# Product order, weight buffers, token layout and reuse of stored sums in a two-level Strassen-Winograd transformer layer

## The diff under test

The products of a step run in the order 5, 7, 1, 6, 4 (5, 1, 7, 6, 4 in the second FFN). The buffer of each weight block comes from a table that `slots` computes: it takes the buffer whose present block is used up first. The joining of the products moves: block C22 is finished after product 6 and C21 after product 4. The activations are laid out in 512-token chunks, so a block of the residual or of the gate is moved by one DMA with runs twice as long. The second FFN has the same weights as the first, so it loads the stored S2 instead of c, forms S1 = S2 + a and S3 = d - S2, makes product 6 straight from the loaded S2, and stores no S2.

```diff
@@ -30,15 +30,36 @@
 
 
 class Proj:
-    def __init__(self, name, J, kind, ln, scale=1.0):
+    def __init__(self, name, J, kind, ln, scale=1.0, again=None):
         self.name, self.J, self.kind, self.ln, self.scale = name, J, kind, ln, scale
+
+
+        self.again = again
+        self.s2name = again or name
+
+
+def slots(projs):
+
+    last = {"c": 7, "d": 4, "a": 1, "s1": 6, "b": 2, "s": 3}
+    busy = [(-1, None, None)] * NRAW
+    for q, p in enumerate(projs):
+        for b, j in p.loads:
+            k = min(range(NRAW), key=lambda i: busy[i][0])
+            p.slot[(b, j)] = k
+            p.before[(b, j)] = busy[k][1:]
+            prev = busy[k]
+            n = 1 if prev[1] is None else prev[1].nth[prev[2]] + 1
+            p.nth[(b, j)] = n
+            busy[k] = (10000 * q + p.at[(last[b], j)].s, p, (b, j))
+    return [(b[1].nth[b[2]]) for b in busy]
 
...
     projs = [Proj("w12A", 16, "gate", True), Proj("w3A", 8, "res", False, 0.5),
              Proj("qkv", 12, "qkv", True), Proj("wo", 8, "res", False, 1.0),
-             Proj("w12C", 16, "gate", True), Proj("w3C", 8, "res", False, 0.5)]
-    n = dict(mm=0, ev=0, S=0, L=0, Z=0, U=0, F=0, a1=0, a2=0, raw=0, k=0, pst=32, s2=0)
+             Proj("w12C", 16, "gate", True, again="w12A"),
+             Proj("w3C", 8, "res", False, 0.5, again="w3A")]
...
         for j in range(p.J):
-            order = (1, 5, 4, 6, 7) if j == 0 else ((5, 1, 7, 4, 6) if j == p.J - 1
-                                                   else (5, 1, 6, 4, 7))
+            if j == 0:
+                order = (1, 5, 7, 6, 4)
+            elif p.again:
+                order = (5, 1, 7, 6, 4)
+            else:
+                order = (5, 7, 1, 6, 4)
...
+        third = "s1" if p.again else "c"
         for j in range(p.J):
-            for b in (("a", "c", "d") if j == 0 else ("c", "d", "a")):
+            for b in (("a", third, "d") if j == 0 else (third, "d", "a") if not p.again
+                      else (third, "a", "d")):
                 p.loads.append((b, j))
         for j in range(p.J):
             p.loads.append(("b", j))
...
             if u.i == 6:
-                names = [("U2", j), ("U4", j)]
-                if j == p.J - 1:
-                    names += [("U3", j), ("C22", j), ("C21", j)]
-            elif u.i == 7 and j != p.J - 1:
-                names = [("U3", j), ("C22", j), ("C21", j)]
+                names = [("U2", j), ("U4", j), ("U3", j), ("C22", j)]
+            elif u.i == 4:
+                names = [("C21", j)]
...
-            last6 = u.i == 6 and j == p.J - 1
-            if (u.i == 7 and j != p.J - 1) or last6:
-                names = [("C22", 1, 1, (ZB5A, ZB5B)[j % 2]), ("C21", 1, 0, ZB4)]
+            if u.i == 6:
+                names = [("C22", 1, 1, (ZB5A, ZB5B)[j % 2])]
+            elif u.i == 4:
+                names = [("C21", 1, 0, ZB4)]
...
 
         def sub(k, i):
-            return xs[k][:, 2048 * i:2048 * i + 2048]
+
+            if i < 3:
+                return xs[k][:, 2048 * i:2048 * i + 2048].rearrange("p (c n) -> p c n", c=8)
+            kq, t = (i - 3) // 2, (i - 3) % 2
+            return xs[k][:, 6144 + 4096 * kq:10240 + 4096 * kq].rearrange(
+                "p (c t n) -> p c t n", c=8, t=2)[:, :, t]
 
         def block4(k):
             return xs[k][:, 0:8192] if k in (0, 4) else xs[k][:, 6144:14336]
 
+        def chunks(k):
+
+            return block4(k).rearrange("p (k c n) -> p k c n", k=2, c=8)
+
         def mov(u, name):
 
             i = {"A": 4, "B": 3, "C": 6, "D": 5, "T1": 0, "T2": 1, "T3": 3, "T4": 2}[name]
...
@@ -360,14 +394,17 @@
         def wsrc_of(p, u):
 
             j = u.j
-            if u.i in (5, 6):
+            if u.i == 5 or u.i == (7 if p.again else 6):
                 return wsum
-            key = {1: ("a", j), 4: ("d", j), 7: ("c", j), 2: ("b", j), 3: ("s", j)}[u.i]
-            return raw[p.raw[key] % NRAW]
+            key = {1: ("a", j), 4: ("d", j), 6: ("s1", j), 7: ("c", j), 2: ("b", j),
+                   3: ("s", j)}[u.i]
+            return rawb(p, key)
+
+        def rawb(p, key):
+            return raw[p.slot[key]]
 
         def raw_wait(e, p, key):
-            n = p.raw[key]
-            e.wait_ge(wr[n % NRAW], 16 * (n // NRAW + 1))
+            e.wait_ge(wr[p.slot[key]], 16 * p.nth[key])
...
                 sy.wait_ge(dev, 8 * (tq + 1))
                 for kh in range(2):
                     sy.dma_start(
-                        out=xn["wo"][kh, T].rearrange("p (k t n) -> p k t n", k=2, t=2)[:, :, tt],
+                        out=xn["wo"][kh, T].rearrange("p (k t n) -> p k t n", k=16, t=2)[:, :, tt],
                         in_=xs[(0, 4)[tq % 2]][:, 4096 * kh:4096 * kh + 4096].rearrange(
-                            "p (k n) -> p k n", k=2)
+                            "p (k n) -> p k n", k=16)
                     ).then_inc(aost[tq % 2], 16)
 
 
             def raw_load(g, n):
                 p, (b, j) = loads[n]
-                m = n - NRAW
-                if m >= 0:
-                    q, (c, i) = loads[m]
+                q, before = p.before[(b, j)]
+                if q is not None:
+
+                    c, i = before
                     if c == "c":
                         g.wait_ge(mm, q.at[(7, i)].mm1)
+                    elif c == "s1":
+                        g.wait_ge(mm, q.at[(6, i)].mm1)
+                        g.wait_ge(dS, q.at[(7, i)].S)
                     elif c == "d":
                         g.wait_ge(mm, q.at[(4, i)].mm1)
                     elif c == "a":
                         g.wait_ge(mm, q.at[(1, i)].mm1)
                         g.wait_ge(dS, q.at[(7, i)].S)
-                        g.wait_ge(dS, q.at[(6, i)].S)
+                        if not q.again:
+                            g.wait_ge(dS, q.at[(6, i)].S)
                     elif c == "b":
                         g.wait_ge(mm, q.at[(2, i)].mm1)
                         g.wait_ge(dS, q.at[(3, i)].S)
                     else:
                         g.wait_ge(mm, q.at[(3, i)].mm1)
-                if b == "s":
-                    if j == 0:
+                dst, done = raw[p.slot[(b, j)]][:, :], wr[p.slot[(b, j)]]
+                if b in ("s", "s1"):
+                    if j == 0 and not p.again:
                         g.wait_ge(s2st, 16 * p.ns2)
-                    g.dma_start(out=raw[n % NRAW][:, :], in_=s2d[p.name][j]
-                                ).then_inc(wr[n % NRAW], 16)
+                    g.dma_start(out=dst, in_=s2d[p.s2name][j]).then_inc(done, 16)
                 else:
-                    g.dma_start(out=raw[n % NRAW][:, :], in_=wsrc[p.name][j, blkno[b]]
-                                ).then_inc(wr[n % NRAW], 16)
+                    g.dma_start(out=dst, in_=wsrc[p.name][j, blkno[b]]).then_inc(done, 16)
 
             @blk.gpsimd
...
-                                    sy.dma_start(
-                                        out=rbuf(b.r)[:, 512 * e:512 * e + 512].rearrange(
-                                            "p (t c) -> p t c", t=2),
-                                        in_=ressrc[p.name][b.h, b.T].rearrange(
-                                            "p (k t c n) -> p k t c n", k=2, t=2, c=8)[:, e, :, b.j]
-                                    ).then_inc(rld[b.r], 16)
+                                sy.dma_start(
+                                    out=rbuf(b.r).rearrange("p (k n) -> p k n", k=2),
+                                    in_=ressrc[p.name][b.h, b.T].rearrange(
+                                        "p (k c n) -> p k c n", k=2, c=8)[:, :, b.j]
+                                ).then_inc(rld[b.r], 16)
 
                         if u is not None and s >= 1 and v.g == 1 and v.j == p.J - 1:
                             if v.i == 5:
...
                                          ).then_inc(zst[ZB1], 16)
-                        if u is not None and u.i == 6:
...
+                                        "p (k c n) -> p k c n", k=2, c=8)[:, b.j % 2, b.j // 2],
+                                    in_=gbuf(b, 2)
                                 ).then_inc(yst[b.y], 16)
                         else:
                             for b in p.by.get(s - 2, []):
                                 sy.wait_ge(dF, b.F)
-                                for e in range(2):
-                                    sy.dma_start(
-                                        out=resdst[p.name][b.h, b.T].rearrange(
-                                            "p (k t c n) -> p k t c n", k=2, t=2, c=8)[:, e, :, b.j],
-                                        in_=rbuf(b.r)[:, 512 * e:512 * e + 512].rearrange(
-                                            "p (t c) -> p t c", t=2)
-                                    ).then_inc(rst[b.r], 16)
+                                sy.dma_start(
+                                    out=resdst[p.name][b.h, b.T].rearrange(
```

(155 more changed lines are left out.)

8 lines of the change are left out of this document (removed).

## The program it belongs to

```python
def _L0_attn_ref(hidden_states, Wq, Wk, Wv, Wo):      # H = 32, KV = 8, D = 128
    ...
    q = (hidden_states @ Wq).reshape(B, S, H, D)
    k = (hidden_states @ Wk).reshape(B, S, KV, D)
    v = (hidden_states @ Wv).reshape(B, S, KV, D)
    ...
    scores = jnp.einsum('bshd,bstd->bsht', q, k) / scale
    attn = jax.nn.softmax(scores, axis=-1)
    out = jnp.einsum('bsht,bstd->bshd', attn, v).reshape(B, S, HS)
    return out @ Wo

def _L0_ffn_ref(x, w12, b12, w3, b3):                 # M = K = 4096
    x12 = jnp.einsum('bsk,mk->bsm', x, w12) + b12
    x1, x2 = jnp.split(x12, 2, axis=-1)
    x4 = jax.nn.silu(x1) * x2
    return jnp.einsum('bsm,nm->bsn', x4, w3) + b3

x = x + 0.5 * _L0_ffn_ref(_layernorm(x, axis=-1), w12, b12, w3, b3)
x = x + _L0_attn_ref(_layernorm(x, axis=-1), Wq, Wk, Wv, Wo)
x = x + 0.5 * _L0_ffn_ref(_layernorm(x, axis=-1), w12, b12, w3, b3)
```

## Baseline

| | before |
|---|---|
| time, median of 3 runs | 4391.95 us (4380.57 to 4450.34) |
| profiled execution: its own time | 4389.57 us |
| its span, slowest core | 4388.0 us |
| TensorE matmul busy | 3422.2 us, 78% |
| TensorE weight load busy | 2445.4 us, 56% |
| VectorE busy | 2555.0 us, 58% |
| ScalarE busy | 1493.0 us, 34% |
| granted TensorE clock, cores | 0.884 to 0.890 |
| DMA moved by the core | 743 MB, 169 GB/s |
| chain that ended last | TensorE 52%, DMA 27%, VectorE 10%, issue 5%, ScalarE 4% |

### Profiler output for the unedited kernel

One profiled execution on the slowest core, in us unless ns is written; L12 is line 12 of the kernel. 1 busy time (PEld: TensorE's weight loads), 2 busy tenths in 40 slices (PEclk: granted clock), 3 DMA queues, 4 the chain that ended last, 5 costly groups with the idle time before them and its releaser, 6 DMA issues.

```text
span 4388.0 us, 71415 instructions; the slowest of 8 cores (4364.9 to 4388.0 us)
## 1 busy us (share of the span) xinstructions
PE 3422.2 (78%) x25248; PEld 2445.4 (56%) x25248; DVE 2555.0 (58%) x3004; ACT 1493.0 (34%) x3299; POOL 206.7 (5%) x424
## 2 busy tenths in 40 slices
PE   4688888984887738989874588773889988958977
PEld 2455665773555515666664355561666666846656
DVE  3655556766455666555655554566655557766566
ACT  3233333552333522222333133341333334523334
POOL 0000000000000000000001000000000000000000
PEclk8799999997998968999775799896999999978988
DMA  8355556894567984666885456797555558867788
GB/s 145 88 129 135 137 137 169 204 210 148 139 165 204 228 198 109 145 142 163 206 209 180 151 141 171 198 242 175 131 136 135 132 131 215 221 169 174 184 236 239
DMA packets 273307, 743.00 MB, mean 169 GB/s; under 512 B 22336, under 2 KB 177984, under 8 KB 214848
## 3 DMA queue, kind: packets, MB, share of 16 engines
q0 software_dynamic: 51264, 381.80, 44.1%
q1 hardware_dynamic: 221696, 356.63, 23.8%
HBM read 841.21 MB, written 207.62 MB: 239 GB/s over the span
## 4 chain that ended last, share of the span: by engine, by line
PE 52%; DMA 27%; DVE 10%; issue 5%; ACT 4%; SPq 1%; DVEq 0%; ACTq 0%; another core or an unknown queue 0%; POOL 0%; POOLq 0%
PE bk L771 31%; PE bk L870 19%; DMA raw<-w 7%; DMA xs<-x 4%; DMA raw<-wqkv 2%; DMA raw<-wo 1%; DMA xs<-xin 1%; DMA xs<-qd 1%; ACT fin L1045 1%; DMA xs<-xn_w3C 1%; DVE raw L1113 1%; DMA xn_w3A<-fin 1%; DVE xs L1168 1%; DVE xs L1170 1%; DVE xs L1208 1%
## 5 line engine op out<-in xcount | busy, mean ns | idle before, releaser
L870 PE MATMUL bk<-xs,raw 128*128 128x512 f16 x4352 | 1050.1, 403 | 344.9 <-DMA raw<-w 146.2
L870 PEld LDWEIGHTS bk<-xs,raw 128*128 128x128 f16 x4352 | 442.9, 103 | 912.6 <-issue 481.1
L771 PE MATMUL bk<-xs,wlb 128*128 128x256 f16 x5440 | 698.1, 284 | 88.2 <-ACT e1b L1008 88.1
L771 PE MATMUL bk<-xs,wla 128*128 128x256 f16 x5440 | 684.1, 280 | 104.4 <-ACT e1a L1008 104.4
L771 PE MATMUL bk<-xs,raw 128*128 128x256 f16 x4896 | 625.0, 279 | 59.8 <-DVE wlb L1082 50.6
L771 PEld LDWEIGHTS bk<-xs,wlb 128*128 128x128 f16 x5440 | 549.6, 102 | 191.0 <-issue 105.1
L771 PEld LDWEIGHTS bk<-xs,wla 128*128 128x128 f16 x5440 | 542.6, 100 | 200.5 <-issue 120.3
L771 PE MATMUL bk<-xs,wsum 128*128 128x256 f16 x3264 | 420.6, 281 | 256.4 <-DVE xs L1173 151.3
L771 PEld LDWEIGHTS bk<-xs,raw 128*128 128x128 f16 x4896 | 489.7, 100 | 142.3 <-issue 62.6
L771 PEld LDWEIGHTS bk<-xs,wsum 128*128 128x128 f16 x3264 | 326.5, 100 | 322.5 <-issue 264.3
L1107 DVE TENSOR_TENSOR raw<-raw 128x4096 f16<-128x4096 f16 x68 | 155.8, 2292 | 567.3 <-PE bk L771 531.5
(11 more groups left out here) (118 smaller groups left out, 3409.9 us busy)
## 6 DMA issues: line engine op xcount, KB each, us to landing
raw<-w POOLq DMA_DIRECT2D x192, 1024.0 KB, 12.1
raw<-wqkv POOLq DMA_DIRECT2D x48, 1024.0 KB, 12.5
raw<-wo POOLq DMA_DIRECT2D x32, 1024.0 KB, 13.3
s_w12A<-wsum SPq DMA_DIRECT2D x16, 1024.0 KB, 5.0
raw<-s_w12A POOLq DMA_DIRECT2D x16, 1024.0 KB, 8.1
x<-fin SPq DMA_DIRECT2D x64, 256.0 KB, 3.6
x<-xs SPq DMA_DIRECT2D x64, 256.0 KB, 4.4
xs<-x POOLq DMA_DIRECT2D x8, 2048.0 KB, 36.4
```

The costliest lines, as they stand in the source:

```text
L771: r = t.matmul(ps, wt[:, woff + 128 * c:woff + 128 * c + 128], mv[:, 256 * c:256 * c + 256], start=(first and c == 0), stop=(c == 7), skip ...
L870: r = t.matmul(ps, W[:, o:o + 128], xb[:, kk, :, c], start=(kk == 0 and c == 0), stop=(kk == 1 and c == 7))
```

## Forecast, written ahead of the run

TensorE was taken to bound the first group's steps, starved once in each. Sum: 4392 - 200 (waits) - 70 (slow matmuls) - 35 (reloads, DMA runs) + 65 (late store, VectorE) = 4152 us; predicted 4150 us, range 4060 to 4250 us.

## Timing with the edit

The edit cost 1.5% of the run time.

| | before | after |
|---|---|---|
| time, median | 4395.88 us (4380.57 to 4450.34, 4 runs) | 4580.76 us (4454.31 to 4739.19, 4 runs) |
| ratio to before | | 1.0153, 95% interval 1.0096 to 1.0209 |
| profiled execution: own time, span | | 4461.32 us, 4459.8 us |
| TensorE matmul busy | | 3423.6 us, 77% |
| VectorE busy | | 2498.7 us, 56% |

The kernel became 1.5% slower where 5.5% faster was forecast.

A forecast was written before the change was run, and what follows sets the result against it.

The forecast's parts named there:

- TensorE starved once in each step for block a: First group: product 1 waits for block a's buffer until the previous step's product 7 ends; 200 us of waits removed.
- the starvation and its slow matmuls (200 + 70 us): First group: 200 us of waits removed, plus 70 of the 88 us of slow plain matmuls after a wait.
- the store would pinch the first four projections: S1 overwrites the buffer S2 is stored from; 4.8 us left, landing 6 to 7 us; with late VectorE 65 us.
- the 39 steps counted in the forecast: First four projections: late store and late VectorE together cost about 1.6 us in each of 39 steps, 65 us.
- VectorE would be only some 0.6 us late between products 4 and 7: First four projections: two weight sets of 5.0 us, five or six additions of about 0.65 us, against 7.0 + 6.1 us.
- the second FFN has no pinch: Second FFN: it stores nothing, so no late-store or late-VectorE cost was charged there.
- The 35 us for longer DMA runs and earlier reloads: Stage changes and each last step's first activation reload: longer DMA runs and no early VectorE meeting save 35 us.
- The strongest way to end slower: First four projections: store and loads fight, each step loses 9 us between products 4 and 7; 350 us, about 4440 us.
- an end within 2%: Whole kernel: time within 2% of before, chance 0.05; faster by over 2% 0.93, slower by over 2% 0.02.

## Afterwards

### Why the prediction was wrong

The cause of the slowdown is the store of S2, the weight sum of product 6, in the first four projections. In the new order VectorE overwrites the buffer wsum with the next S1, the weight sum of product 5, as soon as product 6 ends, some 4.8 us after the store that reads it is issued; in the old order this write came 12.3 us after it (627.32 against 615.02). In the same half microsecond as the store, GpSimd starts a weight load, because the new table gives that load block a's buffer, which is free when product 1 ends. The two transfers slow each other and the stores of the first projection, w12A, land after 12.2 us at the median instead of 5.0 us. With that one load held back until the store had landed, the store took 4.4 us and the kernel 4227 to 4231 us, 228 us less than the changed kernel's 4454 to 4461 us. With as many bytes stored beside the same load, but from block d's own buffer, which is not needed so soon (product 3 and the second FFN then use d in S2's place), the store took 14.6 us and the kernel 4204 to 4215 us. So it takes both, the contention and the dependence, and removing either recovers about 225 to 255 us.

Two lines of the kernel before belong here: the old order's write of the next S1, and the landing of its weight loads.

```profile
627.32 2.29 DVE L1095 TENSOR_TENSOR wsum<-raw 128x4096 f16<-128x4096 f16 x1
...
raw<-w POOLq DMA_DIRECT2D x192, 1024.0 KB, 12.1
```

Point by point:

- That TensorE starved once in each step for block a, and that the change ends this: right. The plain products' idle time fell from 345 to 131 us, and the waits for weight blocks went. The size was right too: the old kernel with the buffer table alone took 4122 to 4155 us, where the estimate for the starvation and its slow matmuls (200 + 70 us) gives 4122 us from 4392 us. In its w12A steps TensorE had no gap and took 32.15 us for each, against 38.3 us before.
- That the store would pinch the first four projections: the mechanism was named, its size was wrong, and this is the step that failed. The landing was put at 6 to 7 us for a slack of 4.8 us, and with late VectorE work at 1.6 us a step, 65 us in all. Measured were 12.2 us to landing. A step of w12A took 44.7 us, 12.5 us more than the 32.15 us of the old kernel with the buffer table alone: 7.9 us of them went when the load was held back (36.8 us), and 4.6 us stayed. Over the kernel, holding the load back was worth 228 us, which is 5.8 us for each of the 39 steps counted in the forecast. The figure of 5.0 us belonged to a store in the old order, issued 19.4 us after that step's three loads (615.02 against 595.64), which land in 12.1 us at the median: it had the engines to itself. The 12.1 us of the loads, which ran side by side in the same kernel, was the nearer row.
- The delay is passed on and grows. In one step of w12A in the changed kernel the store lands 8.4 us after product 6 ends; its landing moves S1, S1 moves the sums of product 5, and TensorE stands 6.85 us. Its granted clock over the w12A steps fell from 0.94 to 0.86: the 16 matmuls after that gap took 3.57 us at a granted clock of 0.50 (1.2 GHz), where they take 1.91 us at the full clock of 2.4 GHz. The slow matmuls that the change removed from product 1 came back in product 5: the group that reads wsum grew from 420.6 to 477.6 us.
- That VectorE would be only some 0.6 us late between products 4 and 7 left out ScalarE. In a step of the kernel with the load held, VectorE makes product 5's weights before it joins product 6, so the activation of block C22 starts late; ScalarE takes its work in the program's order, and its copy of product 5's results out of PSUM (622.81 us) stands behind that activation (621.57 to 622.91 us). TensorE waits 2.37 us for that copy inside product 5, and the 24 matmuls behind the wait take 4.45 us instead of 2.78 us. Together that is 4.0 us of the 4.6 us by which a step is longer there than in the old kernel with the table alone. In w12A's steps this copy was all that TensorE waited for, 42.3 us in 14 steps with the load held and 38.0 us with block d stored; in the old kernel with the table alone it waited for nothing there. The two kernels stayed some 75 and 55 us above the forecast of 4152 us. The account is read from the traces and was not tested by a run of its own.
- That the second FFN has no pinch: right for the store, of which there is none. From its first load to the end it took 1342.5 us against 1407.2 us before, and a step of its first projection 35.2 us (3288.45 to 3745.89 over 13 steps) against 37.4 us (3186.63 to 3598.31 over 11). But the wait for ScalarE's copy is there too, 2.30 us in the step at 3452 us and 30.1 us over these 13 steps, in which TensorE waited for nothing else. The old kernel with the table alone took 32.16 us for such a step (2927.29 to 3345.40 over 13) and 1311.9 us for the whole second FFN (2780.67 to 4092.6, core 3), although it made and stored every S2. So the new order cost time in the second FFN as well, and what the loading of stored sums is worth was not isolated.
- The 35 us for longer DMA runs and earlier reloads had no row behind them; no run isolated them, and they stay open.
- The strongest way to end slower was this same pinch, priced at 9 us a step and about 4440 us. The changed kernel's 4454 to 4461 us are close to it. Both lie 1 to 2% above the time before, and an end within 2% had been given a chance of 5%.

The Trainium skill, in "DMA: Bandwidth & Descriptors", section "Queues, rings and completion order", says that each DMA engine takes turns between the queues it has work for. By that rule a store and a load that start together slow each other. The trace agrees: in eleven steps of the changed kernel in which a load was issued 0.5 us before the store, the load landed after 11.6 to 13.4 us and the store after 11.7 to 13.5 us; in one step of the kernel with the load held, the store landed after 4.1 us and the load behind it after 9.1 us, 13.2 us together.

### What to carry to other kernels

Before an order is changed, list for every buffer that a DMA reads the time from the store's issue to the next write, and price the landing by a transfer of that size beside a load, not by its median in an order where it ran alone. A load released just before a store whose buffer is needed soon should wait for it if it has slack: one added wait was worth 228 us here. When the fault is which buffer a load must wait for, try the new allocation in the old order first: alone it was worth about 6% (4122 to 4155 us), more than any version of the new order here (4204 us at best).

### What the runs showed of the hardware

A 1 MB store from SBUF in w12A's steps landed in 4.2 to 5.0 us at the median where no load started beside it, and in 12.2 and 14.6 us beside one load of a weight block that is converted from fp32 to fp16 on the way. Such a load then landed about as late as the store (12.4 and 13.2 us in one step of the changed kernel), against 8.9 us for a load issued 7 us earlier. In the old kernel with the buffer table alone TensorE was busy without a gap for 386 us of w12A's steps on all eight cores, and six of them, all four of one die among them, were granted the full clock throughout.
